# A four-layer transformer kernel: its main stream in parts of 128 tokens in two PSUM banks, and experts that wait by chunk

### Which function is being tuned?

```python
# layer 0: self-attention, cross-attention, feed-forward (16 heads of 8), each added and then normalised
h  = ln(x + mha(x, x, tgt_mask)); h2 = ln(h + mha(h, ctx, src_mask)); x = ln(h2 + relu(h2 @ f1 + b1) @ f2 + b2)
# layer 1: the same order, with masks from zero rows and lengths, causal self-attention, no output projection
x1 = ln(x + attn(x, x)); x2 = ln(x1 + attn(x1, ctx)); x = ln(x2 + ffn(x2))
# layer 2: linear attention (8 heads of 16); an encoder over the context, a decoder over x
c = enc(ctx + ctx); x = x + ln(lin(x, x) @ wm0); x = x + ln(lin(x, c) @ wm1); x = x + ln(relu(x @ w1) @ w2)
# layer 3: pre-normalised self- and cross-attention, then 8 experts (128 -> 512 -> 128, Gelu), two chosen per token
q = ln(x); x = x + mha(q, q); x = x + mha(ln(x), ln(ctx))
h = ln(x); gates = softmax(top2(h @ rw.T + rb)); x = x + sum_e gate[e] * (gelu(h @ fc1[e].T + b1[e]) @ fc2[e].T + b2[e])
```

### Which lines change?

In four kinds of main-stream steps (`turn`, `out_turn`, `out_product`, `down`) the product of the second 128 tokens stays in the `W` bank, and that of the first 128 goes into an `SA` bank, with a semaphore of its own. ScalarE copies the first part of a transposition, VectorE the second. Products that follow wait for each part by itself, and so do the statistics, which no longer wait for ScalarE's copy of the residual. The fillers become fewer. An expert waits for the former expert's hidden values by chunk instead of for all, the router comes behind the first up-projections, the gates' transposition and the experts' bias leave the `W` banks, and the last expert's sum and the store go by 128 tokens. The order of steps is also rewritten in places (not shown).

```diff
-KEEP_WARM = {"turn": 10, "out_product": 2, "up": 2, "down": 2, "lin_kv": 2, "lin_out": 2, "out_turn": 2, "logits": 2}
+KEEP_WARM = {"turn": 8, "up": 2, "lin_kv": 2, "lin_out": 2, "out_turn": 2}
...
+HALVED = ("turn", "out_turn", "out_product", "down")
...
+        def half_banks(st):
+            if st.s:
+                return [W[st.w % 2]] * TT
+            return [W[st.w % 2], SA[1 + st.base.get("first_half", 0) % 2]]
...
 # TensorE
+                def halves(st):
+                    wide(st.w)
+                    if st.s == 0 and st.base.get("stile"):
+                        pe.wait_ge(sem["stile"], st.base["stile"])
+                    return half_banks(st)
+                def half_done(st, t, ins):
+                    if t:
+                        ins.then_inc(wide_full, 1)
+                    elif st.s == 0:
+                        ins.then_inc(sem["first_half"], 1)
+                def turned_half(st, t):
+                    if t == 0 or st.s:
+                        pe.wait_ge(sem["turned"], st.own["turned"])
+                    else:
+                        pe.wait_ge(sem["turned_by_dve"], st.own["turned_by_dve"])
...
                 def queries(st):
-                    pe.wait_ge(sem["turned"], st.own["turned"])
-                    pe.matmul(wide(st.w)[:, 0:T], weights(st.weight), XT[0][:, :], start=True, stop=True) \
-                      .then_inc(wide_full, 1)
+                    bank, w = wide(st.w), weights(st.weight)
+                    for t in range(TT):
+                        turned_half(st, t)
+                        last = pe.matmul(bank[:, half_slice(t)], w, XT[0][:, half_slice(t)], start=True, stop=True)
+                    last.then_inc(wide_full, 1)
...
                 def out_product(st):
...
-                    bank = wide(st.w)
-                    add_x(bank)
-                    pe.wait_ge(sem["turned"], st.own["turned"])
-                    for t in range(TT):
-                        last = pe.matmul(bank[:, t * 128:(t + 1) * 128], OF[0][:, t * 128:(t + 1) * 128],
-                                         weights(st.wo), start=False, stop=True, skip_group_check=True)
-                    last.then_inc(wide_full, 1)
+                    banks = halves(st)
+                    add_x(banks)
+                    for t in range(TT):
+                        turned_half(st, t)
+                        half_done(st, t, pe.matmul(banks[t][:, half_slice(t)], OF[0][:, half_slice(t)],
+                                                   weights(st.wo), start=False, stop=True, skip_group_check=True))
...
                 def expert(st):
                     w, e = st.w, st.e
-                    pe.wait_ge(sem["turned"], st.own["turned"])
...
                     if e >= 1:
-                        pe.wait_ge(sem["prob"], st.own["prob"])
                         bank = wide(w)
                     for c in range(CHUNKS):
                         if e < EXPERTS:
...
-                            pe.matmul(ST[n % EXP_BANKS][:, 0:T], EXPERT[:, 0, e, c * 128:(c + 1) * 128], XT[0][:, :],
-                                      start=True, stop=True).then_inc(prob_full, 1)
+                            chunk(st, ST[n % EXP_BANKS], EXPERT[:, 0, e, c * 128:(c + 1) * 128], XT[0], c + e) \
+                                .then_inc(prob_full, 1)
                         if e >= 1:
-                            for i in range(c * TT, (c + 1) * TT):
-                                t, d = i // CHUNKS, i % CHUNKS
+                            pe.wait_ge(sem["prob"], by[f"mix{e - 1}"].base["prob"] + c + 1)
+                            for t in range(TT):
...
 # ScalarE
                 def turn(st):
-                    w = wide(st.w)
+                    half, w = own_half(st)
                     if st.g:
-                        act.activation(dst[:, :], w[:, 0:T], ACT.Identity, bias=col(st.g[1]), scale=col(st.g[0])) \
-                           .then_inc(sem["turned"], 1)
+                        act.activation(dst[:, half], w[:, half], ACT.Identity, bias=col(st.g[1]),
+                                       scale=col(st.g[0])).then_inc(sem["turned"], 1)
...
 # VectorE
+                def turn(st):
+                    if st.s:
+                        return
+                    wait_half(st, 1)
+                    dst, src = XT[0][:, half_slice(1)], halves(st)[1]
+                    if st.g:
+                        dve.wait_ge(cols_loaded, 16)
+                        ins = dve.tensor_scalar(dst, src, col(st.g[0]), col(st.g[1]), ALU.mult, ALU.add)
+                    else:
+                        ins = dve.tensor_copy(dst, src)
+                    ins.then_inc(sem["turned_by_dve"], 1)
...
                 def stats(st):
...
-                        src = tokens(wide(by[st.of].w))
+                    src = halves(by[st.of]) if st.src == "PSUM" else whole({"R": R[s], "X": X, "C": C}[st.src])
...
-                    own(st, "residual", "summed")
+                    if st.src != "PSUM":
+                        own(st, "residual", "summed")
                     for t in range(TT):
-                        dve.bn_stats(BN[s][:, t, 0:6], src[:, t, :]).then_inc(dve_chain, 1)
+                        if st.src == "PSUM":
+                            wait_half(by[st.of], t)
+                        dve.bn_stats(BN[s][:, t, 0:6], src[t]).then_inc(dve_chain, 1)
...
     add("logits", "r", ["h3"])
     add("gates", "g")
     for e in range(EXPERTS + 1):
-        add("expert", f"mix{e}", [f"mix{e - 1}", "g"] + ["bias"] * (e >= 2) if e else ["r"], e=e)
+        add("expert", f"mix{e}", [f"mix{e - 1}", "g"] + ["bias"] * (e >= 3) if e else ["h3"], e=e)
```

More of the change, by code:

```diff
@@ L515 @@
-a5s2 a5e0/2 a5m3/0 a5n1 a5e0/3 a5m3/1 a5e1/0 a5m3/2 a5m3/3 a5n2 a5e1/1 a5v0 a5e1/2 a5e1/3 a5r0 a5s3 a5n3 a5e2/0
-a5e2/1 a5v1 a5e2/2 a5e2/3 a5r1 a5e3/0 a5e3/1 a5e3/2 a5v2 a5e3/3 a5r2 a5v3 a5r3 o5t o5 n14s n14 h3 r g mix0 mix1 gt
-bias mix2 mix3 mix4 mix5 mix6 mix7 mix8 store
+load0 x a0w load1 a0q a0ql a0k a0qs0 a0ks0 mb a0qs1 a0ks1 a0m0/0 a0m0/1 a0m0/2 a0m0/3 c a0s0 a0m1/0 a0m1/1 masks
+a0m1/2 a0m1/3 a0m2/0 a0n0 mn a0e0/0 a0m2/1 a0m2/2 cc a0e0/1 a0e0/2 a0e0/3 a0m2/3 a0s1 a0n1 a0m3/0 a0m3/1 a0e1/0
@@ L518 @@
+mix1 gt mix2 bias mix3 mix4 mix5 mix6 mix7 mix8 store
 """.split()
@@ L535, in plan @@
         n, wide = uses(kind, p)
+        if s == 0 and kind in HALVED:
+            n["first_half"] = 1
+            if kind in ("turn", "out_turn"):
+                n["turned_by_dve"] = 1
         assert not wide or all(len(released) + len(wide) <= w + WIDE_BANKS for w in open_banks.values()), name
@@ L886, in turn @@
                             pe.wait_ge(sem["summed"], st.own["summed"] - TT + t + 1)
[L887 to L888 removed]
+                        half_done(st, t, pe.transpose(banks[t][:, half_slice(t)], src[:, t, :], identf[:, :]))
                 def masks(st):
@@ L1115, in out_turn, with add_x @@
                     pe.wait_ge(sem[st.of], st.own[st.of])
-                    bank = wide(st.w)
+                    banks = halves(st)
                     for t in range(TT):
-                        last = pe.transpose(bank[:, t * 128:(t + 1) * 128], OT[st.s][:, t, :], identf[:, :])
-                    last.then_inc(wide_full, 1)
-                def add_x(bank):
+                        half_done(st, t, pe.transpose(banks[t][:, half_slice(t)], OT[st.s][:, t, :], identf[:, :]))
+                def add_x(banks):
                     for t in range(TT):
-                        pe.matmul(bank[:, t * 128:(t + 1) * 128], identf[:, :], X[:, t, :], start=(t == 0), stop=False,
+                        pe.matmul(banks[t][:, half_slice(t)], identf[:, :], X[:, t, :], start=True, stop=False,
                                   skip_group_check=True)
@@ L1129, in out_product @@
                     if not st.acc:
-                        pe.wait_ge(sem["turned"], st.own["turned"])
-                        times(st.w, OF[st.s], weights(st.wo))
+                        banks = halves(st)
+                        for t in range(TT):
+                            turned_half(st, t)
+                            half_done(st, t, pe.matmul(banks[t][:, half_slice(t)], OF[st.s][:, half_slice(t)],
+                                                       weights(st.wo), start=True, stop=True))
                         return
@@ L1135, in out_product, with chunk @@
                             pe.wait_ge(sem[name], st.own[name])
-                    bank = wide(st.w)
-                    add_x(bank)
-                    pe.wait_ge(sem["turned"], st.own["turned"])
+                    banks = halves(st)
+                    add_x(banks)
                     for t in range(TT):
-                        last = pe.matmul(bank[:, t * 128:(t + 1) * 128], OF[0][:, t * 128:(t + 1) * 128],
-                                         weights(st.wo), start=False, stop=True, skip_group_check=True)
-                    last.then_inc(wide_full, 1)
```

(102 more changed lines are left out.)

127 lines of the change are left out of this document (71 added, 56 removed).

### What does the profiler show before the change?

How to read it: one execution, slowest core, us unless ns; L and a number is a source line. 1 busy time by engine, 2 the same in 40 slices (tenths; PEclk the granted TensorE clock), 3 DMA queues, 4 the chain that set the end, 5 groups by cost and what they waited for, 6 DMA issues and landing times. The chain is left out here.

```text
span 291.9 us, 5226 instructions; the slowest of 8 cores (288.3 to 291.9 us)
## 1 busy us (share of the span) xinstructions
PE 246.6 (84%) x1805; PEld 153.9 (53%) x1805; DVE 165.9 (57%) x583; ACT 122.7 (42%) x254; POOL 48.8 (17%) x123
## 2 busy tenths in 40 slices
PE   5789987898988997668978887878987799889995
PEld 2446444554645774344534544436633464478885
DVE  6698267963336946789564465448733882341111
ACT  6426723564423553224713221134752169254441
POOL 7811020400320110202004220210101010000000
PEclk9979999999997999999999999959999789999999
DMA  6140693400002400040010000003200100000000
GB/s 153 40 120 1 207 317 110 148 1 0 11 18 51 151 3 0 16 159 1 4 26 2 0 0 3 0 18 81 102 1 2 27 1 3 1 2 0 0 2 18
DMA packets 10209, 13.15 MB, mean 45 GB/s; under 512 B 1104, under 2 KB 7368, under 8 KB 10056
## 3 DMA queue, kind: packets, MB, share of 16 engines
q1 hardware_dynamic: 10040, 12.79, 14.9%
q10 hardware_dynamic: 144, 0.04, 0.1%
HBM read 10.27 MB, written 0.13 MB: 36 GB/s over the span
## 5 line engine op out<-in xcount | busy, mean ns | idle before, releaser
L1377 ACT ACTIVATE P<-ST 128x512 f32<-128x512 f32 (+1 forms) x96 | 51.6, 583 | 24.5 <-PE ST L1063 14.7
L862 PE MATMUL SA<-max_pick,identb 128*128 128x512 bf16 x154 | 38.6, 379 | 0.0
L1843 DVE TENSOR_REDUCE NEG<-SA 128x2 f32<-128x512 f32 x48 | 29.4, 681 | 0.8 <-PE SA L1017 0.8
L1515 POOL TENSOR_TENSOR RS<-MV,minus_half 128x2 f32<-128x2 f32 x15 | 10.6, 706 | 99.0 <-DVE MV L1665 99.0
L1100 PE MATMUL W<-P,V 128*32 128x256 f32 (+1 forms) x384 | 24.9, 376 | 1.5 <-ACT P L1377 1.1
L1839 DVE CUSTOM_DVE_ANT_0 HB<-SA,mask_q 128x256 f32<-128x256 f32 x64 | 22.7, 420 | 0.9 <-PE SA L1017 0.5
L1017 PE MATMUL SA<-PK,PQ 128*128 128x256 bf16 (+1 forms) x96 | 17.0, 281 | 6.2 <-DVE NEG L1843 3.0
L1355 ACT ACTIVATE PQ<-W,ones_row 64x512 bf16<-64x512 f32 x20 | 13.6, 682 | 20.1 <-PE W L961 19.9
L1443 ACT ACTIVATE HB<-ST,COL 128x256 f32<-128x256 f32 x32 | 15.1, 475 | 16.1 <-PE ST L1256 16.1
L1848 DVE COPY OG<-W 128x256 f32<-128x256 f32 x24 | 10.2, 425 | 20.2 <-PE W L1100 20.2
L862 PEld LDWEIGHTS SA<-max_pick,identb 128*128 128x128 bf16 x154 | 15.1, 98 | 11.6
(11 more groups left out here) (259 smaller groups left out, 435.7 us busy)
## 6 DMA issues: line engine op xcount, KB each, us to landing
EXPERT<-in_expert_mats SPq DMA_DIRECT2D x8, 512.0 KB, 4.8
ROW<-in_rows SPq DMA_DIRECT2D x1, 1796.0 KB
SQ<-Q SPq DMA_DIRECT2D x36, 32.0 KB
MAT<-in_mats SPq DMA_DIRECT2D x2, 512.0 KB, 11.9
MAT<-in_mats SPq DMA_DIRECT2D x1, 768.0 KB, 12.8
MAT<-in_mats SPq DMA_DIRECT2D x1, 704.0 KB, 4.9
SK<-K SPq DMA_DIRECT2D x18, 32.0 KB
MAT<-in_mats SPq DMA_DIRECT2D x1, 516.0 KB, 13.8
```

What stands on the lines that cost most here:

```text
L862: pe.matmul(SA[0][:, :], identb[:, :], max_pick[:, :, :].rearrange("p j c -> p (j c)"), start=True, stop=True)
L1377: act.activation(P[:, *probs(st.g, st.k, 0, used)], ST[n % EXP_BANKS][:, 0:used], ACT.Exp, scale=ATTN_SCALE).then_inc(sem["prob"], 1)
L1843: ins = dve.tensor_reduce(dst, tile, AX.X, ALU.max)
```

### How fast was the old version?

| | |
|---|---|
| median of 3 runs | 292.81 us (292.63 to 293.21) |
| the profiled execution, its time and its span | 293.79 us, 291.9 us on the slowest core |
| spans of the 8 cores | 288.3 to 291.9 us |
| busy: PE, DVE, ACT, POOL | 246.6, 165.9, 122.7, 48.8 us |
| filler matmuls (L862 in the profile) | 154, one 379 ns, 38.6 us busy in all |
| experts' part, 255.0 to 291.9 us | PE busy 31.6, ACT 15.6, DVE 7.9 us, granted clock 1.00 |
| ScalarE copy out of PSUM with scale and bias, 128x256 (L1315) | 563 ns |
| plain ScalarE copy out of PSUM, 128x256 and 128x128 (L1318, L1368) | 377 and 275 ns |

### Faster or slower?

Faster: a run takes 3.2% less time than it did.

| | before | after |
|---|---|---|
| median of the runs | 293.01 us (4 runs, 292.63 to 293.92) | 283.76 us (4 runs, 282.58 to 284.47) |
| after to before | | 0.9676, 95% interval 0.9630 to 0.9722 |
| spans of the 8 cores, one execution | 288.3 to 291.9 us | 278.6 to 282.8 us |
| mean granted clock of the 8 cores, same execution | 0.975 | 0.977 |
| fillers | 154 | 112 |

The kernel became 9.25 us faster; 279.8 us had been forecast, with a range up to 286.0.

A forecast was written before the change was run, and what follows sets the result against it. TensorE was taken to bound the experts' stretch, and serial chains passing all 256 tokens from engine to engine the stretches between attentions. 292.8 - 6 (experts) - 7 (chains) = 279.8 us, range 275.5 to 286.0.

The forecast's parts named there:

- the two places: Experts, 6 us off; serial chains between the attentions, roughly 10 us counted and 7 taken.
- A pause and a slow first product: Every expert but the last: 0.17 us pause and 0.67 instead of 0.43 us up-projection; waits by chunk save 3.2 us.
- The start: Start of the experts: TensorE stands behind all four Gelus, 1.78 us; waiting for the first alone saves about 1.3.
- Router, bias and tail: Experts: router's product and bias behind running experts, last sum and store by halves; 1.5 us more.
- the step that the prediction named: Last output projection: 256-column copy of 0.57 us becomes two of 128 columns on two engines, estimated 0.3 each.
- The sum behind the 7: Serial chains: projections, feed-forwards, linear attentions and the rest, written as roughly 10 us, of which 7 taken.
- four projections: Output projections in the serial chains: 1.0 to 1.4 us gained.
- five more places: Three feed-forwards and two linear attentions in the serial chains: about 0.7 us gained.
- the small item of the sum: Last output projection: each first half starts some 0.2 us earlier, part of about 1.4 us there.
- the fillers: Last output projection: two filler matmuls that stood on the chain are taken out, 0.43 us.
- the copy of the residual: Last output projection: the statistics' wait for this copy is taken out, 0.39 us.
- The risk that it named, the clock: TensorE's clock could fall at more chains with 42 fewer fillers, giving about 296 us; slower 0.04.

### Why was the prediction right, and where its sum was off?

The main cause of the gain is that the serial chains between the attentions hand on 128 tokens at a time: with all waits set back to both parts, and everything else of the change kept, the kernel took 290.45 us instead of 283.76. The experts' waits by chunk (128 of 512 hidden values) and the moved router and bias are the second cause: alone, on the kernel before, they took the time from 293.19 to 290.07 us; that is as far as the whole change gets without the waits by part. Fewer fillers come third: with the old number of them the changed kernel took 285.61 us, and the stages in which they stand lost 2.06 us. With the old order of steps it took 285.89 us; by the mean span of the 8 cores over all runs that is 1.05 us more, and where it comes from is open. The second copying engine is worth nothing net: with ScalarE copying both parts the kernel took 283.72 us. The pieces overlap and do not have to add up to 9.25.

- **The direction and the two places were right.** The prediction saw two gains, in the experts and in the serial chains between the attentions, and both came: 3.6 us and 6.8 us by stages, means of the cores. Of the 6.8, 0.38 is the router, which the prediction had counted with the experts.

- **The experts were sized too high: 6 us forecast, 4.0 measured with the router.** The forecast had three terms:
  - *A pause and a slow first product, 0.4 us for each of eight experts, 3.2 us.* The size was right for one expert: the distance from one to the next went from 3.92 to 3.52 us. But in the trace before only five experts have both, and the pause stands once more ahead of the last down-projections. From the first of these pauses to the end the kernel took 24.67 us before, and from the same up-projection 22.33 after: 2.3 us.
  - *The start, 1.3 us.* The prediction took the Gelus on the chain (1.78 us) for idle time of TensorE, which in fact worked beside them and waited 0.61 us. From the first up-projection to the first down-projection it went from 3.11 us to 2.86, with the router's 0.34 now inside: 0.6 us.
  - *Router, bias and tail, 1.5 us.* They gave 1.1: 0.27 by the router (0.61 us in front before, 0.34 inside now), 0.81 in the stretch with the bias, where TensorE no longer waits 0.57 us for a sum of VectorE, and nothing by the last sum and store in parts (2.86 us from the last sum to the end before, 2.87 after).

- **The chains came out near the forecast, but not by the step that the prediction named, and the agreement is in part luck.** All stages ahead of the first Gelu together gave 6.5 us, 6.1 without the router, against 7 taken. The sum behind the 7 was loose: its items (four projections at 1.0 to 1.4 us, five more places at 0.7 if that is meant for each, and 0.3) come to 7.8 to 9.4 us and not to the 10 that it wrote, of which 3 were then taken off. The step that it named was that the copy of 0.57 us would become two of about 0.3 side by side on two engines. The copies of 128 columns take 0.46 us on ScalarE and 0.41 on VectorE, so halving the width saves 0.11 of 0.56 us. The Trainium skill, "ScalarE: Activation LUTs", section "Rules for kernel authors", puts an activation at about 0.3 us fixed and 0.83 ns for each element; the trace agrees, as 563 - 456 = 107 ns for 128 elements is 0.84 ns each, with some 0.35 us left. And the second engine hardly matters: on the chain ahead of the experts it is worth 0.10 us, because on ScalarE the second copy ends only 0.13 us later, and TensorE is still on the product of the first part when it does. Only without waits by part does it count, 0.5 us on that same chain.

- **What carried the chains was the small item of the sum.** That each first part starts some 0.2 us earlier was one clause. It works at every hand-over: statistics behind a product, copy behind a transposition, product behind a copy. On the chain after attention 4 the waits by part are worth 0.74 us of the 1.22 gained, the fillers 0.27 (0.43 forecast). The rest of that chain's gain, to which the copy of the residual that the statistics no longer wait for belongs (0.39 forecast), was not run alone; nor were the two banks.

- **Three stages between or ahead of the attentions gave nothing, and the sum had counted one of them in full.** That one is the chain after attention 0, with an output projection at 1.0 to 1.4 us: it gained 0.11 us, because TensorE waits 1.73 us for the sum with bias rows that are still being loaded. The start became 0.81 us longer, because VectorE's half of the first copy stands behind its own constants; with ScalarE copying both it was 1.11 us shorter again. The chain after attention 2 became 0.26 us longer: VectorE's copy stands there behind the linear attention of the side stream (the work that runs ahead on the context), but with ScalarE copying both only 0.10 us came back, as ScalarE's first copy starts behind the side stream too. The prediction took 3 us off the chains because VectorE and ScalarE also carry the side stream and because the attentions might give some back. The first reason held for the chain after attention 2; the attentions gave nothing back (together 0.63 us shorter).

- **The risk that it named, the clock, did not come, but fillers do move it.** With 42 fillers fewer the mean granted clock is 0.973 to 0.977 in the runs, that of the kernel before 0.975 to 0.983. Put back into the changed kernel they raise it to 0.983 to 0.989 and in the profiled execution attentions 2 and 3 are 1.05 us shorter together; they cost 2.06 us on the chains and in the experts.

### What carries over to other kernels?

In a serial chain over several engines, hand on parts, with a semaphore for each part; here the parts also lay in different PSUM banks, which no run took apart from the waits. A hand-over gains the producer's time on the last part (0.24 us for a projection, 0.27 us for a transposition on the chain ahead of the experts), and that is more than a second engine for the copy brought (0.10 us on the same chain). Before counting a wait on the chain as idle time of the engine behind it, read that engine's own idle time: 1.78 us of Gelus were 0.61 us of waiting. Price a half-width copy from a row of that width, not by halving (456 ns against 563 here). Before giving an engine a part of a chain, look at what stands in its queue at that moment; a copy behind another stream's work can cost more than it saves.

### What did the runs show of the hardware that was not expected?

Fillers on a chain and the clock pull against each other at this size. 42 more filler matmuls raised the mean granted clock from about 0.976 to 0.987, and the kernel was still 1.85 us slower. And where the clock falls is not fixed by the program up to that point: two kernels that are the same ahead of the experts had a mean granted clock of 0.88 between 86 and 100 us on 2 and on 6 of their 8 cores, one execution of each, and attention 2 differed by 0.49 us. A difference of that size in one stage of one execution is no sign of the change under test.
